# The second attention of a fused block: two heads' score products on two halves of the rows, and maxima taken one group ahead

### What is the reference?

```python
def _layernorm(x, axis=-1, eps=1e-05):
    m = jnp.mean(x, axis=axis, keepdims=True)
    v = jnp.var(x, axis=axis, keepdims=True)
    return (x - m) / jnp.sqrt(v + eps)
...
    Q = proj(q, Wq, bq)
    K = proj(k, Wk, bk)
    V = proj(v, Wv, bv)
    scores = jnp.einsum('bhqd,bhkd->bhqk', Q, K)
    attn = jax.nn.softmax(scores, axis=-1)
    out = jnp.einsum('bhqk,bhkd->bhqd', attn, V)
    out = out.transpose(0, 2, 1, 3).reshape(B, S, D)
    return jnp.einsum('bsd,ed->bse', out, Wo) + bo
...
    x = x + jnp.tanh(g_xattn[1]) * _L1_xattn_ref(_layernorm(x, axis=-1), ctx_1024, ctx_1024, L1_xattn_Wq, ...)
```

### Which lines change?

One head's stack now takes 48 rows (three terms of 16 channels) and two more for its maxima, and the two heads of a pair lie on rows 0 to 49 and 64 to 113; before, a product took 96 rows with the keys of two heads side by side, and the scores all 128 rows. The scratch holds the three stacked rows of a channel next to each other. A maxima unit is one head with its 256 queries (two products of 256 columns) and no longer two heads with 128 queries (one product of 512 columns). Units run seven ahead of the body of their batch, over three banks. The rows of maxima are copied once by ScalarE and sent to the stacked queries by two transfers; the selecting rows are ones. The values accumulate in one bank, copied in two halves. The normalisation after the attention goes to ScalarE for all batches but the last two, with two small GpSimd operations more. Identity products (`keep_awake`) stand before each unit of body 0, around its first query projection, and in the last body. The bodies are unrolled; the loops are gone.

```diff
-AHEAD = (2, 1, 2, 2, 1, 1, 1, 1, 1, 1, 1, 1, 1, 0, 0, 0)
...
+LEAD = 7
+STACK = 3 * DK
+TERMS = STACK + 2
...
+FIRST_UNITS = (2, 2, 2, 1, 2, 1, 1, 1, 1, 1, 1, 1, 2, 2, 2, 1)
+ROWS_AFTER = (6, 5)
...
+TENSOR_SIDE = (("values 2 1", "values 3 0"), ("values 3 1",), ("heads 0", "heads 1"), ("values 0 0", "values 0 1"),
+               ("values 1 0", "values 1 1"), ("turn",), ("out 0 0", "out 0 1"), ("out 1 0", "out 1 1", "values 2 0"))
+OF_THIS = ("values 0 0", "values 0 1", "values 1 0", "values 1 1", "values 2 0")
+LAST_QUERIES = {1: "turn", 2: "project 0", 3: "project 1"}
+SCALAR_SIDE = {3: ("copy 1",), 9: ("copy 0",), 11: ("turn",), 12: ("norm 0",), 13: ("norm 1",)}
+
+VECTOR_SIDE = {1: ("add 0",), 2: ("add 1", "stats 0"), 3: ("stats 1",), 5: ("aggregate", "variance"), 6: ("divide", "scale 0"),
+               7: ("scale 1",), 14: ("maximum",)}
...
+def units_at(b, h):
+
+    first = HEADS * (b + 1)
+    if b == 0:
+        at = first + sum(FIRST_UNITS[:h])
+        return list(range(at, at + FIRST_UNITS[h]))
+    return [first + LEAD + h] if first + LEAD + h < HEADS * B else []
+
+
+def bank_of(unit):
+
+    return (0, 1, 5)[(unit - HEADS) % 3]
...
-        KS = gu(3072, 6144, F16).rearrange("p (z u e k) -> p z u e k", z=3, u=PAIRS, e=2)
+        KS = gu(3072, 3072, F16).rearrange("p (z u k) -> p z u k", z=3, u=PAIRS)
...
+        def scr(dram, row, g):
+
+            return dram.rearrange("(g p w) t -> g w p t", g=DC, p=P)[g, row]
+
+        def stack(dram, e, b):
+
+            return dram.rearrange("(u e x) t -> e x u t", e=2, x=STACK)[e, :, :, ds(b * S, S)]
...
-            for part, buf in enumerate((KH, KL)):
+            for row, buf in enumerate((KH, KH, KL)):
...
+                for e in range(2):
+                    sp.dma_start(KS[64 * e:64 * e + STACK, slot], stack(k_dram, e, b)).then_inc(s_(f"stack_in{slot}"), 16)
...
+            def load_rows(b):
+
+                sp.wait_ge(s_("mt_sb"), b + 1)
+                for eo in range(2):
+                    row = 64 * eo + STACK
+                    sp.dma_start(QS[row:row + 2, b % 3], MT[96 + eo:128:2, :]).then_inc(s_("rows_in"), 16)
...
+                for row, buf in enumerate((KH, KL, KH)):
+                    for g in range(DC):
+                        sp.dma_start(scr(q_dram, row, g)[:, ds(b * S, S)], buf[:, b, g]).then_inc(s_("q_out"), 16)
...
-                u, c = divmod(n, QT)
-                dve.tensor_reduce(NMX[:, c, 2 * u:2 * u + 2], bank(at + c).rearrange("p (e k) -> p e k", e=2), AX.X, ALU.max, negate=True).then_inc(s_("sm_free"), 1)
+                if n == 0 and b > 0:
+                    dve.wait_ge(s_("mn_ready"), b)
+                of = at + n % 2 if b == 0 else bank_of(HEADS * b + n)
+                dve.tensor_reduce(NMX[:, :, n], bank(of).rearrange("p (c k) -> p c k", c=QT), AX.X, ALU.max, negate=True).then_inc(s_("sm_free"), 1)
...
+                    for unit in units_at(b, h):
+                        maxima(*divmod(unit, HEADS))
+                        if unit % HEADS == HEADS - 1:
+                            max_parts(unit // HEADS)
...
-            with dve.Fori(0, 2) as i:
-                vbody(2 * i + 2, 0)
-                vbody(2 * i + 3, 1)
-            vbody(6, 0)
-            vbody(7, 1, ahead=False)
+            for b in range(2, B):
+                vbody(b)
...
+            def copy_rows(b, at=7):
 
                 act.wait_ge(s_("mt_ps"), b + 1)
-                src = bank16(at)[96:128, 0:S].unsqueeze(1).broadcast_to([32, PAIRS // 2, S])
-                act.activation(QS[96:128, slot, half_ * PAIRS // 2:(half_ + 1) * PAIRS // 2], src, ACT.Copy).then_inc(s_("max_placed"), 1)
+                if b > 0:
+                    act.wait_ge(s_("rows_in"), 32 * b)
+                cp(MT[96:128, :], bank16(at)[96:128, 0:S]).then_inc(s_("mt_sb"), 1)
...
+                if what[:4] == "copy":
+                    z = int(what[-1])
+                    act.wait_ge(s_("pt_free"), PAIRS * (b + 1) + 4 * (z + 1))
+                    cp(OT[:, 2 * z:2 * z + 2].rearrange("p g q -> p (g q)"), bank(4)).then_inc(s_("ot_ready"), 1)
...
+            def norm(b, c):
+
+                act.wait_ge(s_("a_rstd"), b + 1)
+                act.activation(H[:, 2 * b + c], X[:, 2 * b + c], ACT.Identity, bias=bnmr[:, b % 2, c:c + 1], scale=brstd[:, b % 2, c:c + 1]).then_inc(s_("an_ready"), 1)
...
+            copy_rows(0, 5)
+            load_table(ACT.Exp)
+            query_high(B - 2)
...
+            def smax(b, n, at=0, awake=0):
+
+                u, e = divmod(n, 2)
+                rows = slice(64 * e, 64 * e + STACK)
+                to = at + e if b == 0 else bank_of(HEADS * b + n)
+                pe.wait_ge(s_("sm_free"), HEADS * b + n + (b == 0))
+                keep_awake(to, awake)
+                for c in range(QT):
+                    last = mm(bank(to)[:, c * S:c * S + S], QS[rows, b % 3, u, c * P:c * P + P], KS[rows, b % 3, u], start=True, stop=True)
+                last.then_inc(s_("smax_ps"), 1)
...
+            keep_awake(2, 3)
+            project(B - 2, 0)
+            project(B - 2, 1)
+            keep_awake(2, 3)
+            def scores(b, u, e):
+
+                rows = slice(64 * e, 64 * e + TERMS)
+                if u == 0 and e == 0:
+                    pe.wait_ge(s_("rows_in"), 32 * (b + 1))
                 pe.wait_ge(s_("pt_ready"), HEADS * b + 2 * u + e + 1)
                 for k in range(QT):
-                    last = mm(bank(2 + e)[:, k * S:k * S + S], KS[:, slot, u, e, k * P:k * P + P], QS[:, slot, u], start=True, stop=True)
+                    last = mm(bank(2 + e)[:, k * S:k * S + S], KS[rows, b % 3, u, k * P:k * P + P], QS[rows, b % 3, u], start=True, stop=True)
...
+                for r in range(4):
+                    last = mm(bank(4)[32 * r:32 * r + 32, (g % 2) * S:(g % 2) * S + S], VX[:, b % 3, k, 4 * g + r], PT[:, 2 * g + r // 2, r % 2, k],
+                              start=(k == 0), stop=(k == QT - 1))
+                if k == QT - 1:
+                    last.then_inc(s_("pt_free"), 2)
...
+            def next_maxima(b, h):
+
+                for unit in units_at(b, h):
+                    ahead, n = divmod(unit, HEADS)
+                    if n == 0:
+                        pe.wait_ge(s_(f"stack_in{ahead % 3}"), 64 * (ahead // 3 + 1))
+                    smax(ahead, n, awake=1 if b == 0 else 0)
+
+            def pbody(b):
+
+                for u in range(PAIRS):
+                    if u == 0:
+                        next_maxima(b, 0)
+                    scores(b, u, 0)
+                    if u > 0:
+                        next_maxima(b, 2 * u)
+                    scores(b, u, 1)
+                    next_maxima(b, 2 * u + 1)
...
+                    if b == B - 1 and len(TENSOR_SIDE[u]) == 1:
+                        keep_awake(0, 2)
```

More of the change, by code:

```diff
@@ L328, in _ @@
             first_queries(2)
-            for b in range(3, B):
+            store_queries(3)
+            store_queries(4)
+            load_rows(0)
+            for b in range(5, B):
                 store_queries(b)
-                sp.wait_ge(s_("q_out"), 64 * (b + 1))
+            load_rows(1)
+            sp.wait_ge(s_("q_out"), 96 * B)
             for b in range(3, B):
@@ L336, in _ @@
                 load_queries(b, b % 3)
+                load_rows(b - 1)
+            load_rows(B - 1)
             for t in range(NT):
@@ L356, in _ @@
             pool.memset(ones[:, :], 1.0).then_inc(s_("constants"), 1)
[L357 to L361, removed]
             def rsqrt(n, ts):
@@ L376, in rsqrt_batch, with rsqrt_mean @@
                 pool.wait_ge(s_(f"{name}_rstd"), b + 1)
+            def rsqrt_mean(b, p):
+                pool.wait_ge(s_("a_var"), b + 1)
+                pool.tensor_scalar(bnmean[:, p], bmv[:, p, :, 0], -1.0, 1.0, ALU.mult, ALU.mult)
+                pc.step(pool.tensor_tensor(brstd[:, p], bvare[:, p], half[:, 0:QT], ALU.pow))
+                pool.tensor_tensor(bnmr[:, p], bnmean[:, p], brstd[:, p], ALU.mult).then_inc(s_("a_rstd"), 1)
+                pool.wait_ge(s_("a_rstd"), b + 1)
             rsqrt(1, slice(0, 2))
@@ L462, in _ @@
                     v_slot(b + 3, b % 3)
-                rsqrt_batch("a", b, b % 2)
+                if b < B - 2:
+                    rsqrt_mean(b, b % 2)
+                else:
+                    rsqrt_batch("a", b, b % 2)
             def odd_products(c):
@@ L881, in _, with vbody @@
             LATE = ("add 0", "add 1", "stats 0", "stats 1", "aggregate", "variance", "norm 0", "norm 1", "maximum")
-            def vbody(b, p, behind=2, ahead=True, queries=False):
-                m = 0
+            def vbody(b, queries=False):
+                p = b % 2
                 for h in range(HEADS):
[L886 to L893, removed]
+                    for unit in units_at(b, h):
+                        maxima(*divmod(unit, HEADS))
+                        if unit % HEADS == HEADS - 1:
+                            max_parts(unit // HEADS)
```

(133 more changed lines are left out.)

92 lines of the change are left out of this document (21 added, 71 removed).

### Where does the old version spend its time?

How to read it: one execution, slowest core, us unless ns; L and a number is a source line. 1 busy time by engine, 2 the same in 40 slices (tenths; PEclk the granted TensorE clock), 3 DMA queues, 4 the chain that set the end, 5 groups by cost and what they waited for, 6 DMA issues and landing times.

```text
span 465.5 us, 7799 instructions
## 1 busy us (share of the span) xinstructions
PE 408.7 (88%) x2737; PEld 256.5 (55%) x2737; DVE 365.1 (78%) x754; ACT 327.6 (70%) x470; POOL 139.3 (30%) x120
## 2 busy tenths in 40 slices
PE   2999899789999929988899888999999998869974
PEld 2889688545544404456788653545655554533343
DVE  2779957756877997997878876788898883477997
ACT  4747488686658886878577568787777778429970
POOL 3111199530006777540211104300110100005626
PEclk9999999999999968989999989999999999999999
DMA  8930100603100000000044212122022000000005
GB/s 260 347 117 0 46 0 2 180 29 128 33 3 0 0 0 1 0 1 0 1 131 131 58 39 67 34 68 69 7 63 68 1 0 1 1 0 0 2 0 182
DMA packets 35072, 24.09 MB, mean 52 GB/s; under 512 B 3552, under 2 KB 34400, under 8 KB 34912
## 3 DMA queue, kind: packets, MB, share of 16 engines
q1 hardware_dynamic: 34464, 23.67, 16.7%
q10 hardware_dynamic: 576, 0.00, 0.1%
HBM read 17.37 MB, written 6.29 MB: 51 GB/s over the span
## 4 chain that ended last, share of the span: by engine, by line
PE 57%; DVE 25%; ACT 9%; issue 5%; POOL 2%; DMA 1%; DVEq 0%; SPq 0%; ACTq 0%; POOLq 0%
PE PS L1472 15%; PE PS L1617 7%; PE PS L1570 5%; PE PS L1547 5%; PE PS L1605 4%; DVE GU L801 4%; PE PS L1563 3%; PE PS L1335 3%; PE PS L1381 3%; PE PS L1363 2%; PE PS L1638 2%; DVE gmx L955 2%; PE PS L1395 1%; PE PS L1402 1%; DVE GU L948 1%
## 5 line engine op out<-in xcount | busy, mean ns | idle before, releaser
L801 DVE TENSOR_REDUCE GU<-PS 128x2 f32<-128x512 f32 x128 | 82.2, 681 | 18.0 <-PE PS L1570 16.6
L1472 PE MATMUL PS<-KQ,W 128*128 128x512 f16 x396 | 89.6, 386 | 4.4 <-ACT GU L1174 3.8
L1258 ACT ACTIVATE GU<-PS 128x512 f32<-128x512 f32 x128 | 73.5, 598 | 26.5 <-PE PS L1605 24.8
L1472 PEld LDWEIGHTS PS<-KQ,W 128*128 128x128 f16 x396 | 38.8, 99 | 51.0 <-ACT GU L1174 4.1
L371 POOL TENSOR_TENSOR brstd<-bvare,half 128x2 f32<-128x2 f32 x16 | 11.9, 746 | 160.4 <-DVE bvare L872 105.4
L1010 ACT ACTIVATE GU<-PS 128x512 f32<-128x512 f32 (+1 forms) x64 | 40.0, 657 | 22.0 <-PE PS L1472 11.6
L1570 PE MATMUL PS<-GU 96*128 96x512 f16 x128 | 45.8, 384 | 9.4 <-DVE GU L801 5.7
L1605 PE MATMUL PS<-GU 128*128 128x256 f16 x256 | 48.3, 273 | 1.8 <-ACT GU L1258 1.5
L432 POOL TENSOR_TENSOR GU<-GU 128x1024 int32<-128x1024 int32 x12 | 28.1, 2357 | 32.2 <-DVE GU L706 32.2
L1605 PEld LDWEIGHTS PS<-GU 128*128 128x128 f16 x256 | 22.6, 98 | 21.8 <-ACT GU L1258 7.5
L1547 PE MATMUL PS<-W,GU 128*128 128x256 f16 x288 | 33.1, 272 | 1.4 <-issue 1.4
(11 more groups left out here) (211 smaller groups left out, 861.3 us busy)
## 6 DMA issues: line engine op xcount, KB each, us to landing
GU<-k_scratch SPq DMA_DIRECT2D x48, 64.0 KB, 2.4
GU<-q_scratch SPq DMA_DIRECT2D x24, 128.0 KB, 2.6
k_scratch<-KQ SPq DMA_DIRECT2D x4, 512.0 KB, 5.4
q_scratch<-KQ SPq DMA_DIRECT2D x32, 64.0 KB, 1.7
out<-H SPq DMA_DIRECT2D x16, 128.0 KB, 1.8
GU<-in_ctx SPq DMA_DIRECT2D x4, 256.0 KB, 3.5
GU<-in_mask_BxS_ik SPq DMA_DIRECT2D x1, 1024.0 KB, 7.5
ui<-in_ctx SPq DMA_DIRECT2D x4, 256.0 KB, 5.9
```

What stands on the lines that cost most here:

```text
L801: dve.tensor_reduce(NMX[:, c, 2 * u:2 * u + 2], bank(at + c).rearrange("p (e k) -> p e k", e=2), AX.X, ALU.max, negate=True).then_inc(s_(" ...
L1258: act.activation(PT[:, u, e].rearrange("p c q -> p (c q)"), bank(2 + e), ACT.Exp).then_inc(s_("pt_ready"), 1)
L1472: last = mm(out_, W0[:, n, wz, d * 768 + j * P:d * 768 + j * P + P], XT[xz][:, d, TW * c:TW * c + TW], start=(e == 0 and d == 0), stop=(e ...
```

### How fast was the old version?

| | before |
|---|---|
| median of 3 runs (lowest to highest) | 467.19 us (467.17 to 467.29) |
| profiled execution: time, its span | 467.4 us, 465.5 us |
| TensorE busy | 408.7 us (88%), 2737 matmuls |
| VectorE busy | 365.1 us (78%) |
| ScalarE busy | 327.6 us (70%) |
| GpSimd busy | 139.3 us (30%) |
| bytes moved by DMA | 24.09 MB |
| chain that ended last | PE 57%, DVE 25%, ACT 9%, issue 5% |

### Faster or slower?

New time over old: 0.988, so faster.

The changed kernel took 462.08 us (median of four runs, 459.77 to 464.85) against 467.24 us for the kernel before in the same comparison: a ratio of 0.988, 95% interval 0.983 to 0.993. The runs fell on two levels, 459.8 and 460.0 us at a mean granted clock of 0.983, and 464.2 and 464.9 us at 0.970 and 0.976; the profiled execution is the one of 464.18 us, span 462.4 us. The kernel before has two such levels as well: in the last comparison its 13 runs took 465.7 to 467.2 us at 0.98 and 469.4 to 470.6 us at about 0.97.

The account below looks back on a forecast made before the run. VectorE was to set the steady bodies' pace at 14.2 us. Gains of 9.4 us there and 3.5 in body six, less losses of 1.5, 1 and 1, gave 9.4 us: 457.8, stated as 457.5 us, range 451 to 465.

Parts of the forecast that it names:

- The steady bodies: Five bodies of the second attention: 14.2 us each, 1.9 us gained in each, 9.4 us in all.
- TensorE's share: Steady body: products on different halves of the rows, if they overlap, take up to 3 us a body from TensorE.
- What sets their pace: Steady bodies: VectorE sets the pace at 14.16 - 0.7 = 13.5 us plus some waits, taken as 14.2.
- Body 6: Seven maxima less, 4.8 us of VectorE; the body falls to ScalarE's 12.5 us, 3.5 us gained.
- Body 0, the first batch's: Seven maxima more; VectorE had idle time, but identity runs and doubled products fill TensorE: 1.5 us lost.
- Before the bodies: First rows through a transfer instead of two placements, 1 us lost; scratch half as many bytes again, 1 us lost.
- The strongest way to the other side: Halves do not overlap, TensorE keeps 15.2 us a body, kernel near 470 us; slower by over 0.2%: 0.15.

Follow-up runs that it names:

- the one of 459.8 us: The changed kernel with identity products in body 6 too; this profiled run took 459.83 us, the median of ten runs was 462.27 us.

### Why was the prediction right, and where it was not?

The prediction was 457.5 us (451 to 465), faster with a chance of 0.80. Measured were 462.1 us against 467.2: the direction and the range held, the gain was 5 us where 9.7 were forecast.

**The main cause.** The kernel is faster because a steady body of the second attention (one batch's 16 heads) fell from 16.08 to 14.20 us, and that needs two parts of the change at once. The score and maxima products of neighbouring heads lie on different halves of the array's rows and run at the same time: starts are 0.01 us apart, and TensorE's work a body fell from 15.2 to 13.6 us. With all products put on one half of the rows (the odd heads' scores left out, as many products as before, nothing else undone) the body took 15.95 us and the kernel 474.5 us. And a third bank lets the maxima products run ahead of the reductions: with two banks and the overlap kept, the body took 15.57 us, and the time from the first exponential to the last was 7.2 us longer. The whole kernel then took 468.4 to 475.5 us, so that price is known best in the bodies.

**The steady bodies: right.** Forecast were 14.2 us a body and 9.4 us over five; measured 14.20 us and 9.7 us over five. TensorE's share was to fall by up to 3 us a body; it fell by 1.6. The overlap itself takes 2.3 us from it (15.9 us with all products on one half), but the same products without the overlap are more work than before (15.9 against 15.2).

**What sets their pace: right as a sum, wrong in what one term is worth.** The prediction let VectorE set it, at 14.16 us less 0.7 us for two normalising passes (two of 408 ns are 0.8), plus 0.7 us of waits. VectorE came out busy 13.6 us of a body of 14.20, and the chain of waits did move to it: of its pieces between 310 and 358 us, VectorE has 9.8 us before and 27.7 after, TensorE 34.9 and 15.8. But sparing VectorE the passes did not shorten the body by 0.7 us. Given back to it, they made the body 14.29 us, 0.09 more, with VectorE busy 14.04 us and alone on the chain. In the changed kernel TensorE too is busy 13.6 us of the 14.20, and its part of the chain, from the rows of maxima on, takes up what VectorE was spared.

**Body 6: the step that failed.** The prediction had the body before the last fall to ScalarE's 12.5 us, 3.5 us gained, since it holds seven reductions less. From the first copy of the attention's output in it to that in the last body it took 15.12 us, where the kernel before took 15.32 (and not the 16.08 from which the 3.5 us are counted): 0.2 us gained. ScalarE does not set it: it is busy 11.4 us of those 15.12. VectorE, busy 8.7 us, still does in the first part, as the nine reductions that are left come one a head until 374.0 us and the rows of maxima wait for the last of them; TensorE waits 0.99 us for these rows. From there TensorE sets it, busy 13.6 us of the 15.12, with another wait of 0.36 us for a copy by ScalarE. The granted clock stood at 0.50 for 3.3 us of that, so that four output products took 2.02 in place of 1.13 us. In a run with the same two waits but without the low clock TensorE was busy 12.4 us and the body took 13.93 us. So of the 2.6 us above 12.5, 1.2 are the clock; the other 1.4 stand there because the body goes by VectorE's last reductions and then by TensorE (12.4 us of work and 1.35 us in those two waits), and not by ScalarE.

**Body 0, the first batch's: mis-sized.** Forecast was a loss of 1.5 us for seven more maxima units and the identity products. From its first exponential to that of the next body it took 21.69 us where it had taken 18.85: 2.8 us lost, in which TensorE is full. The window from 282 to 298 us, which the prediction read as this body, lies for 8.3 of its 16 us in the next one; in body 0 itself TensorE had 2.5 us to spare before and has none now (busy 21.69 us). 23 identity products are, by the 0.42 us for each that the last section shows, an estimated 9.7 us of TensorE's order. With them left out the granted clock fell to 0.50 for two stretches, the body took 24.6 us in place of 24.2 (to the second copy of its output), and the kernel 462.3 us, the same.

**Before the bodies: 2 us forecast, 1.2 to 1.4 us in four of seven runs.** The first exponential came 2.5 us later in the profiled run, but 1.1 us of this stands already at the first transposition of the normalised stream (225.40 against 224.28 us; 223.40 to 225.40 in the seven profiled runs of changed kernels). From that point to the first exponential the kernel before took 46.6 us, four of the seven 47.7 to 48.0 us, the one with all products on one half 49.2, and two others 49.3 and 50.7 us. Part of it is the wait for the queries from the scratch at about 245 us: 0.5 to 0.8 us in five of the seven, 2.12 and 1.93 us in the two others. How much the transfer of the first rows costs was not taken apart.

**After the bodies: not forecast.** At the turn of the last batch's output the kernel after was 5.4 us ahead (398.80 against 404.23 us), at the end 3.1 us. The 2.3 us between are the first gate products of the last feed-forward stage at half clock: eight took 3.45 in place of 1.89 us. Six of the seven profiled runs of changed kernels have such a stretch there; the one of 459.8 us has none. It is of the size of the step between the two levels of time. The kernel before has such levels too, so the change did not bring them; whether it made the low one more frequent, these runs don't tell.

By the two profiled runs the sum is then: 2.5 us lost before the bodies, 2.8 in body 0, 9.7 gained in five steady bodies, 0.2 in body 6 and 1.2 in the last, 2.7 lost after the last exponential: 3.1 us gained in all. The medians differ by 5.2 us, since the profiled run of the changed kernel took 464.2 us, 2.1 above its median, and that of the kernel before 467.4.

The strongest way to the other side was that the halves do not overlap, with 470 us and TensorE at 15.2 us a body. They overlap; where they were kept from it, TensorE had 15.9 us a body and the kernel took 474.5 us, so the price put on that case was 4 us too small.

The lead of seven units and the way of the rows by transfer were not undone by themselves, so what they are worth is not shown. In the run on one half of the rows both were there and the body gained 0.13 us, but TensorE was full there and would have hidden a gain.

### What carries over to other kernels?

Where two engines hand banks to each other, shortening the work of one and adding a bank belong together: here the change without the third bank gave 0.5 us a body, without the overlap 0.1, whole 1.9. When one engine loses work in a body, the next in the table of busy times does not simply take over: follow the chain first. Here the reductions that were left still held up the rows of maxima, and behind them TensorE had its own work and its waits. Identity products that hold the clock up cost TensorE time of their own, and should be tried with and without; twice here they came out even.

### What did the runs show of the hardware?

The granted clock fell where TensorE had gaps, but not each time. In body 6 TensorE waited 0.99 and 0.36 us within 2.4 us; the clock then fell to 0.50 in the two profiled runs of the changed kernel, and stayed at 1.00 in the run without identity products in body 0 and in the one with the normalising on VectorE, which hold the same waits (1.00 and 0.36 us in the latter). The same tail, with TensorE busy 0.98 and 0.48 us in two windows of 2 us before it, went on at 0.50 in one run and, with 1.01 and 0.49 us, at 1.00 in another. The Trainium skill (TensorE: Matmul & The Clock Gate, "What's actually happening") says that the window in which activity is watched runs freely and that the place of a clock change therefore varies from run to run; these two runs agree with it, and it cost 2.3 us of 460.

A change between products over all rows and products over half of them has a price. In body 0 of the kernel after:

```profile
289.10 0.39 PE L1438 MATMUL PS<-ident 128*128 128x512 f16 x1
289.42 0.39 PE L1605 MATMUL PS<-GU 48*128 48x256 f16 x2
289.64 0.38 PE L1650 MATMUL PS<-GU 50*128 50x256 f16 x2
289.96 0.39 PE L1438 MATMUL PS<-ident 128*128 128x512 f16 x1
```

Two half-row products of 256 columns follow two others of their kind after 0.22 us, but an identity product follows them after 0.32 us, and they follow it after 0.32 us, though its 512 columns take about 0.21 us in a row of its own kind (four from 271.04 us on took 1.03 us, the last one 0.39). So each change costs about 0.1 us, and an identity product among half-row products costs 0.42 us. In the kernel before, products over 96 rows and over 128 rows follow each other after 0.22 us, without such a step. The Trainium skill (TensorEngine Tiling (Array Packing), Key Properties) says that changing the tiling mode drains the engine; these steps agree.
